# A rebuilt first batch, a new order in each slot, and a pipeline without a loop, in a decoder layer on one core

## The chip, the core and the metric

The kernel runs on one core of a Trainium2 chip. TensorE does the matrix products, VectorE, ScalarE and GpSimd the element-wise work, and SyncE (SP) issues the DMAs. The engines work through their own lists of instructions and meet at semaphores. The metric is the device time of one execution in microseconds, the median of three runs; a profile of one more execution stands beside it.

## What is computed

A decoder layer with three residual blocks, each behind a layer norm, on x of 16 batches x 256 tokens x 128 channels, in float32:

```python
x = layernorm(x + mamba(x))                      # in_proj, conv over 4 tokens, silu, dt/B/C, selective scan with 16 states
x = layernorm(x + cross_attention(x, context))   # 8 heads of 128, against all 16*64 = 1024 context rows
x = layernorm(x + moe(x))                        # 8 experts of width 128, the best 2 of each token
# the scan, for 256 channels and 16 states:  h = dA[t] * h + dBu[t];  y[t] = sum over states of h * C[t]
# attention: scores are spread by 1.5 around their row mean ahead of the softmax
```

## The kernel before

`run_pipeline` (line 86) calls each engine's `iteration(i)` for i = -3 to 17: six calls written out, a hardware loop for i = 3 to 12, and five written out. One iteration has eight slots, h = 0 to 7, and each slot works on several batches at once: attention of batch i (head g = 8i + h - 2 weighs and scores), the scan of batch i+1, the front of batch i+2 (in projection, conv, silu, dt), the experts of batch i-1, and the output of batch i-2. There is no scheduler: each engine runs its list in the order of the source text, and the order of the `if` blocks inside a slot is the order of the work.

*A slot on TensorE* (line 529): `weigh` chunk 2 of the head before, `scores` chunk 0, `rows` (transposes the row maxima of the head two ahead), `queries` of the head three ahead, `weigh` chunk 3, `row_gaps` and `row_sums` of the first half, `scores` 1, `row_gaps` 2nd half, experts' first product, `scores` 2, `weigh` 0, `scores` 3, `row_sums` 2nd half, experts' second product, `weigh` 1. A score chunk is three fp32r products into one of two banks `st` (lines 437 to 439), so chunk c waits until ScalarE's exponential of chunk c-2 (line 679) has read the bank. `weigh` (line 452) is fp32, eight records a chunk, into the one bank `gb`; each pair of heads is drained from it by VectorE (lines 1075 to 1086). Queries and gaps share the bank `gaps`, so ScalarE copies the queries out of it twice (lines 763, 766) before the gaps product (line 466) may start. The products of the front (`in_w` 585 and 619, x projection 601, group mean 551, dt 636), the out projection (579) and the transpose of x1 (541) share one bank `mb` in a fixed cycle.

*The scan.* For each of a batch's 16 states ScalarE makes `da` (line 688, `decay`), GpSimd `db` (line 863, `drive`), both in a ring of four, and VectorE runs `scan` (974) into the one bank `state`, `read_out` (982, times C in place) and `add_state` (988, into `ysum` in SBUF). `SCANS` and `DECAYS` say which states stand in parts 0, 1 and 2 of each slot. GpSimd makes dt of every batch (878, 901, 904), VectorE `step_w` and `step_s` ahead of it (1063, 1067).

*The first batch.* Between iterations -2 and -1 every engine has a block of work on weights: TensorE folds query, key, value and output weights (403, 409), ScalarE copies key parts, VectorE makes shifted weights, low queries, low keys and key pairs (965, 954, 957 to 959), GpSimd splits w1 (930). In iteration -1 TensorE makes the sixteen value products (422), with ScalarE copying each out (674).

Of the kernel before, what the change touches and what calls it, by code (L numbers as in the profile page):

```python
# [7 lines left out]
ALU = mybir.AluOpType  # L8
# [4 lines left out]
I = 256  # L13
CT = I // 128
N = 16
# [19 lines left out]
DECAYS = [(5, None, None), (6, 7, 8), (9, 10, None), (11, 12, 13), (14, None, None), (15, None, None), (None, 0, 1), (2, 3, 4)]  # L35
FIRST = 6
# [20 lines left out]
def value_parts(h):  # L57

    return range(2 * KT * h // FIRST, 2 * KT * (h + 1) // FIRST)

# [42 lines left out]
def decoder(nc, d, out):  # L103
    with ExitStack() as ctx:
# [18 lines left out]
        def outs_bank(j):  # L123
# [82 lines left out]
                                ((0, H), (H, H + CD), (H + CD, H + 2 * CD), (H + 2 * CD, 2 * H + 2 * CD)))  # L206
        rden = sb("rden", [128, 2, QT])
# [30 lines left out]
        front_loaded = sem("front_loaded")  # L238
        others_loaded = sem("others_loaded")
# [53 lines left out]
        ysum_done = sem("ysum_done")  # L293
        y_ready = sem("y_ready")
# [36 lines left out]
        ]  # L331
        other_loads = [
            (ident[:, :], d["ident"]), (ctx_t[:, :], d["ctx_t"]), (wq_t[:, :, :], d["wq_t"]), (wk_t[:, :, :], d["wk_t"]),
# [3 lines left out]
            (w1[:, :], d["w1"]), (w2[:, :, :], d["w2"]),  # L337
        ]
        FRONT, OTHERS = 16 * len(front_loads), 16 * len(other_loads)
# [7 lines left out]
        def _(sp):  # L347
# [3 lines left out]
            def other_weights():  # L351
                for dst, src in other_loads:
# [42 lines left out]
        def _(pe):  # L395
# [3 lines left out]
            def fold():  # L399
                pe.wait_ge(others_loaded, OTHERS)  # L400
# [11 lines left out]
                pe.wait_ge(fold_set, 4)  # L412
# [3 lines left out]

            def first_values(k):

                kt, half = k // 2, k % 2
                if k >= 2:  # L420
# [108 lines left out]
            def iteration(i):  # L529
                jn, jf, js, jx = i + 3, i + 2, i + 1, i - 1  # L530
                for h in range(HEADS):
# [4 lines left out]
                    experts = valid(je) and h in EXPERT_SLOTS  # L536
                    if valid(js) and h == 7:
# [5 lines left out]
                    if at(i, -1) and h < FIRST:  # L543
                        for k in value_parts(h):
                            first_values(k)
                    if valid_head(g - 1):
                        weigh(g - 1, (hd - 1) % HEADS, 2, pairs)
# [690 lines left out]
```

## Time and profile before

| | |
|---|---|
| median of 3 runs | 1404.1 us (1401.92 to 1407.87) |
| profiled execution | 1403.55 us, its span 1401.8 us |
| TensorE busy | 1302.3 us, 93% of the span |
| VectorE busy | 1213.2 us, 87% |
| ScalarE busy | 1017.9 us, 73% |
| GpSimd busy | 626.2 us, 45% |
| mean granted clock of TensorE | 0.962 |
| instructions | 28031 |

Shares are means over the whole span, and products on TensorE are pipelined, so that its busy time holds short waits too. Where an engine waited, for whom, and what ended last, has to be read stage by stage.

### The profile page before, as it was taken

The page shows a single profiled execution, that of the slowest core. Times are in us where ns is not written, and L with a number is a line of the kernel's source. Part 1 is how long each engine was busy: PE and PEld are TensorE (multiplying, and loading weights), DVE is VectorE, ACT ScalarE, POOL GpSimd, SP SyncE. Part 2 cuts the span into 40 slices and gives each one's busy share as a digit, 9 for nine tenths or more (in the row PEclk, how much of TensorE's full clock was granted, in tenths as well). Part 3 has the DMA queues.
Part 4 walks back from the last instruction along what each step waited for, and adds up shares of the span by engine and source line. Part 5 has one row for each costly group of instructions (what it writes and reads, how often), then busy time and mean ns, then how long its engine had stood idle before and what let it go on. Part 6 is the DMA issues. An engine that isn't in the chain of part 4 may idle for free.

```text
span 1401.8 us, 28031 instructions
## 1 busy us (share of the span) xinstructions
PE 1302.3 (93%) x8288; PEld 1116.3 (80%) x8288; DVE 1213.2 (87%) x2925; ACT 1017.9 (73%) x2282; POOL 626.2 (45%) x517
## 2 busy tenths in 40 slices
PE   4455999999999999999999999999999999999996
PEld 2223888889898888889898888989888888888885
DVE  3989799999999999999999999999999999895333
ACT  4455778788778788787878788787877887775542
POOL 2454544544454544554555535444545534540100
PEclk9665999999999999999999999999999999999997
DMA  5122111220212111211212111221112111110000
GB/s 187 38 91 67 55 45 62 69 66 31 73 61 71 61 37 65 67 65 38 64 60 71 61 41 61 67 65 50 62 50 71 61 39 61 65 35 1 5 1 8
DMA packets 32843, 78.83 MB, mean 56 GB/s; under 512 B 3824, under 2 KB 15408, under 8 KB 32784
## 3 DMA queue, kind: packets, MB, share of 16 engines
q1 hardware_dynamic: 32336, 77.90, 16.8%
q8 instruction: 30, 0.49, 0.1%
q10 hardware_dynamic: 448, 0.20, 0.1%
q14 instruction: 29, 0.24, 0.1%
HBM read 75.46 MB, written 2.62 MB: 56 GB/s over the span
## 4 chain that ended last, share of the span: by engine, by line
PE 74%; DVE 16%; issue 6%; ACT 2%; DMA 1%; DVEq 0%; POOL 0%; SPq 0%; ACTq 0%; POOLq 0%
PE gb L452 27%; PE st L437 7%; PE st L438 7%; PE st L439 7%; DVE state L974 5%; PE gaps L466 5%; PE fb L507 4%; PE sums L476 4%; DVE state L982 3%; DVE ysum L988 2%; DVE vz L1025 2%; PE mb L636 1%; PE fb L492 1%; PE gaps L518 1%; PE sums L526 1%
## 5 line engine op out<-in xcount | busy, mean ns | idle before, releaser
L452 PE MATMUL gb<-vals,p_t 128*128 128x128 f32 x4096 | 525.3, 276 | 2.8 <-DVE acc L1086 2.4
L452 PEld LDWEIGHTS gb<-vals,p_t 128*128 128x128 f32 x4096 | 503.0, 192 | 28.6 <-issue 12.3
L863 POOL TENSOR_TENSOR db<-dtu,b_all 128x512 f32<-128x512 f32 x256 | 357.9, 1411 | 74.0 <-DVE state L974 63.5
L974 DVE TENSOR_TENSOR_SCAN state<-da,db 128x512 f32<-128x512 f32 x256 | 335.1, 1309 | 13.0 <-POOL db L863 4.1
L679 ACT ACTIVATE p_t<-st 128x512 f32<-128x512 f32 x512 | 301.9, 591 | 35.0 <-PE st L439 34.2
L888 POOL TENSOR_TENSOR q_lo<-q_all,q_hi 96x256 fp32r<-96x256 f32 x128 | 109.0, 852 | 360.6 <-ACT q_all L766 360.6
L437 PE MATMUL st<-q_hi,key_hi 97*128 97x512 f32 x512 | 230.8, 451 | 9.3 <-ACT p_t L679 9.3
L688 ACT ACTIVATE da<-dt,a_neg 128x256 f32<-128x256 f32 (+1 forms) x512 | 229.5, 500 | 1.4 <-POOL dt L901 1.2
L718 ACT ACTIVATE w<-gaps 128x512 f32<-128x512 f32 x256 | 152.8, 597 | 78.4 <-PE gaps L466 78.4
L438 PE MATMUL st<-q_lo,key_hi 97*128 97x512 f32 x512 | 203.3, 397 | 0.0
L439 PE MATMUL st<-q_hi,key_lo 97*128 97x512 f32 x512 | 202.3, 395 | 0.0
L996 DVE CUSTOM_DVE_ANT_0 larger<-sums,w 128x512 f32<-128x512 f32 x256 | 175.4, 685 | 19.5 <-PE sums L476 19.5
L982 DVE TENSOR_TENSOR state<-state,c_all 128x512 f32<-128x512 f32 x256 | 177.3, 692 | 8.4
L988 DVE TENSOR_TENSOR ysum<-ysum,state 128x512 f32<-128x512 f32 x256 | 175.4, 685 | 7.6
L760 ACT ACTIVATE q_hi<-sums 1x256 fp32r<-1x256 f32 x128 | 48.3, 377 | 136.7 <-PE sums L526 135.8
L466 PE MATMUL gaps<-key_gap,q_hi 96*128 96x512 f32 x256 | 119.2, 466 | 4.9 <-ACT q_all L766 3.9
L439 PEld LDWEIGHTS st<-q_hi,key_lo 97*128 97x128 f32 x512 | 96.6, 189 | 23.0
L437 PEld LDWEIGHTS st<-q_hi,key_hi 97*128 97x128 f32 x512 | 97.8, 191 | 19.6 <-ACT p_t L679 11.7
L438 PEld LDWEIGHTS st<-q_lo,key_hi 97*128 97x128 f32 x512 | 97.9, 191 | 9.2
L476 PE MATMUL sums<-key_sum,q_hi 96*128 96x512 f32 x256 | 104.3, 407 | 0.5 <-DVE mx L996 0.5
L466 PEld LDWEIGHTS gaps<-key_gap,q_hi 96*128 96x128 f32 x256 | 48.5, 190 | 50.9 <-ACT w L718 16.1
L878 POOL TENSOR_TENSOR step_w<-step_e,step_w 128x512 f32<-128x512 f32 x16 | 25.8, 1615 | 124.0 <-DVE step_w L1063 124.0
(147 smaller groups left out, 1897.4 us busy)
## 6 DMA issues: line engine op xcount, KB each, us to landing
b_all<-bc_rows SPq DMA_DIRECT2D x64, 512.0 KB, 3.6
c_all<-bc_rows SPq DMA_DIRECT2D x64, 512.0 KB, 4.9
x_t<-in_x_t SPq DMA_DIRECT2D x16, 128.0 KB, 2.0
x_tok<-in_x SPq DMA_DIRECT2D x16, 128.0 KB, 4.6
out<-out_tok SPq DMA_DIRECT2D x16, 128.0 KB, 1.8
w<-in_w SPq DMA_DIRECT2D x2, 512.0 KB, 9.4
p_t<-in_wq_t SPq DMA_DIRECT2D x1, 512.0 KB, 6.1
p_t<-in_wo SPq DMA_DIRECT2D x1, 512.0 KB, 7.5
```

The source lines that it names most:

```text
L437: mm(st[c % 2][:, :], key_hi[:, ks], hi, start=True, stop=False)
L438: mm(st[c % 2][:, :], key_hi[:, ks], lo, start=False, stop=False)
L439: mm(st[c % 2][:, :], key_lo[:, ks], hi, start=False, stop=True).then_inc(st_full, 1)
L452: m = mm(gb[:, k:k + H], p_t[:, kt, a, 128 * qt:128 * qt + 128], vals[:, kt, 2 * (h // 2) + a, :], start=kt == 0 and k == 0, stop=kt == KT ...
L466: mm(gaps[:, :], q_hi[0:CD, h, 128 * qt:128 * qt + 128], key_gap[:, :], start=True, stop=True).then_inc(gaps_full, 1)
L679: fn(p_t[:, CH * (h % 2) + c, :, :], st[c % 2][:, :].rearrange("p (a q) -> p a q", a=2), ACT.Exp).then_inc(p_ready, 1)
L688: m = fn(da[:, n % RING, ct, t], dt[:, ct, t], ACT.Exp, scale=a_neg[:, ct, n:n + 1])
L863: tt(db[:, n % RING], dtu[:, :, :], b_all[:, n % HALF:n % HALF + 1, :].to_broadcast([128, CT, L]), ALU.mult).then_inc(db_ready, 1)
L974: v.tensor_tensor_scan(state[:, :], da[:, n % RING].rearrange("p c t -> p (c t)"), db[:, n % RING].rearrange("p c t -> p (c t)"), 0.0, ALU ...
L982: v.tensor_tensor(states, states, c_all[:, n % HALF:n % HALF + 1, :].to_broadcast([128, CT, L]), ALU.mult).then_inc(hc_ready, 1)
L988: v.tensor_tensor(ysum[:, :, :], ysum[:, :, :], state[:, :].rearrange("p (c t) -> p c t", c=CT), ALU.add).then_inc(ysum_done, 1)
L996: v.tensor_tensor_reduce(larger[:, KEYS // 2 * qt:KEYS // 2 * (qt + 1)], sums[:, :], spread[:, qt, :], 0.5, LOWEST, ALU.add, ALU.max, mx[: ...
```

## The change

1. *No loop.* `run_pipeline` calls `iteration` for i = -3 to 17 in Python, so all 21 turns are written out, and every wait is on a constant.
2. *First batch.* Batch 0's states alternate between the banks `state` and `fb`, VectorE reads state n-1 out behind the scan of state n, into a ring of eight pieces of `p_t`, and TensorE sums them into `gb` by products with the identity. The skip term is added by one more product, and y is taken from `gb`.
3. *Steps of batch 0.* The three operations on dt run on VectorE (`first_steps`) instead of GpSimd.
4. *Work on weights.* ident, context and w1 are loaded ahead of the other weights and have a semaphore of their own. The blocks between iterations are spread: TensorE's `fold` to slot 4 of iteration -2, ScalarE's high keys and w1 to slots 3 and 2, VectorE's key pairs, low keys and shifted weights to slots 2 and 4, GpSimd's w1 split to slot 3, VectorE's low queries behind y in slot 6 of iteration -1. ScalarE's fold stays where it was.
5. *Batch 1's scans* follow `SECOND_SCANS`: one state each in slots 6 and 7 of iteration -1 and in slots 0 and 1 of iteration 0, then three each in slots 2 to 5.
6. *Order in a slot, for all batches.* TensorE: `queries` (h < 7) ahead of `scores` 0; `weigh` chunk 2 behind `rows`, next to chunk 3; in-projection gates (h = 0) and out projection (h = 6) earlier, x projection (h = 2) ahead of `scores` 1; x2's transposes, router and dt (h = 3) later. ScalarE: two decays first in the slot; exponential 0 ahead of the two query copies; second half of the gaps ahead of exponential 1 in every slot; exponential 3 directly behind exponential 2. VectorE: residual and moments of x1 ahead of the first row maximum, output normalisation and second half of conv last in the slot, logs of silu later. GpSimd: u ahead of the third drive, and small moves.

```diff
+SECOND_SCANS = {(-1, 6): (None, None, 0), (-1, 7): (1, None, None), (0, 0): (2, None, None), (0, 1): (3, None, None), (0, 2): (4, 5, 6), (0, 3): (7, 8, 9), (0, 4): (10, 11, 12), (0, 5): (13, 14, 15)}
+def first_added(h):
+    return [n - 1 for n in SCANS[(h - 1) % HEADS] if n] + [N - 1] * (h == FIRST)
-    for i in (-3, -2, -1, 0, 1, 2):
+    for i in range(-3, B + 2):
         if i == before and prepare:
             prepare()
         iteration(i)
-    with eng.Fori(3, B - 3) as i:
-        iteration(i)
-    for i in (B - 3, B - 2, B - 1, B, B + 1):
-        iteration(i)
...
+            def first_sum(n):
+                pe.wait_ge(hc_ready, n + 1)
+                mm(gb[:, :], ident[:, :], hc_first(n).rearrange("p c t -> p (c t)"), start=n == 0, stop=False).then_inc(ysum_done, 1)
+            def first_skip():
+                pe.wait_ge(skip_ready, 1)
+                mm(gb[:, :], ident[:, :], ysum[:, :, :].rearrange("p c t -> p (c t)"), start=False, stop=True).then_inc(first_summed, 1)
...
# TensorE, iteration(i), slot h
+                    if valid_head(g + LEAD) and h < HEADS - 1:
+                        queries(i, g, h, nh)
...
-                    if valid_head(g - 1):
-                        weigh(g - 1, (hd - 1) % HEADS, 2, pairs)
...
                     if valid_head(g):
                         scores(g, hd, 0)
                     if valid_head(g + 2):
                         rows(g + 2)
+                    if at(i, -2) and h == 7 or at(i, -1) and h <= FIRST:
+                        for n in first_added(h):
+                            first_sum(n)
+                        if h == FIRST:
+                            first_skip()
+                    if valid_head(g - 1):
+                        weigh(g - 1, (hd - 1) % HEADS, 2, pairs)
                     if valid_head(g + LEAD) and h == HEADS - 1:
-                        queries(i, g, h, nh)
-                    if valid_head(g + LEAD) and h < HEADS - 1:
                         queries(i, g, h, nh)
                     if valid_head(g - 1):
                         weigh(g - 1, (hd - 1) % HEADS, 3, pairs)
...
# ScalarE
+                    if valid_head(g):
+                        exp_scores(g, hd, 0)
                     if valid_head(g + LEAD):
                         act.wait_ge(q_full, g + LEAD + 1)
...
# VectorE
+            def first_steps():
+                dve.wait_ge(step_w_ready, 1)
+                v.tensor_tensor(step_w[:, :, :], step_e[:, :, :], step_w[:, :, :], ALU.subtract).then_inc(step_r_ready, 1)
+                dve.wait_ge(step_r_ready, 1)
+                v.tensor_tensor(dt[:, :, :], step_s[:, :, :], step_w[:, :, :], ALU.add).then_inc(dt_ready, 1)
...
+                v.tensor_tensor(dtu[:, :, :], dt[:, :, :], u[:, :, :], ALU.mult).then_inc(dtu_ready, 1)
...
-                if due(past := N * js + n):
+                if at(js, 0):
+                    if n >= 2:
+                        dve.wait_ge(hc_ready, n - 1)
+                elif due(past := N * js + n):
                     dve.wait_ge(ysum_done, past)
...
+                    def read_part(k):
+                        if at(jd, 0) and ns[k] is not None:
+                            if ns[k]:
+                                read_out(0, ns[k] - 1)
+                            if ns[k] == N - 1:
+                                read_out(0, N - 1)
```

## Rows read from the trace of the kernel before

**Rows 1.** The chain of waits from 300 to 470: start us, us, what.
```profile
306.68 1.06 PE mb L636 x4
...
385.52 1.06 PE mb L636 x4
...
464.07 1.06 PE mb L636 x4
```

**Rows 2.** Windows: busy us (instructions) of each engine, then granted clock, DMA share, GB/s.
```profile
29.00:99.90 70.90, 31.49 (x63) 14.77 (x62) 62.24 (x67) 36.93 (x77) 38.01 (x27) 0.66 0.19 61
...
525.10:1075.00 549.90, 543.74 (x3601) 476.26 (x3601) 518.19 (x1275) 437.01 (x988) 272.56 (x224) 1.00 0.18 59
```

**Rows 3.** Waits of one loop turn (603.70 to 682.25): us in total, times, longest us.
```profile
PEld sums L526 <- DVE mx L996: 0.5, 2, 0.3
...
PE st L437 <- ACT p_t L679: 0.7, 1, 0.7
...
PE gb L452 <- DVE acc L1086: 0.2, 1, 0.2
```

**Rows 4.** Timeline of one slot: start us, us, engine, line, operation.
```profile
576.91 1.05 PE L452 MATMUL gb<-vals,p_t 128*128 128x128 f32 x8
...
577.39 0.37 ACT L766 ACTIVATE q_all<-gaps 96x256 f32<-96x256 f32 x1
...
577.91 0.47 PE L466 MATMUL gaps<-key_gap,q_hi 96*128 96x512 f32 x1
...
580.81 1.06 PE L452 MATMUL gb<-vals,p_t 128*128 128x128 f32 x8
...
581.62 0.48 PE L437 MATMUL st<-q_hi,key_hi 97*128 97x512 f32 x1
```

**Rows 5.** Timeline, the row maximum and `rows` of a slot.
```profile
544.39 0.08 DVE L996 DVE_READ_ACCUMULATOR2_ANT mx<- 128x1 fp32r x1
...
546.16 0.31 PE L526 MATMUL sums<-ident_r,mx 128*97 128x128 f32 x2
```

**Rows 6.** Timeline, the steps and first drives of batch 0.
```profile
25.50 0.43 DVE L1063 TENSOR_SCALAR step_w<-step_e 128x512 f32<-128x512 f32 x1 [4.36 <-ACT step_e L840]
...
26.16 1.66 DVE L1067 SCALAR_TENSOR_TENSOR step_s<-step_in,step_l 128x512 f32<-128x512 f32 x1 [0.23 <-ACT step_l L844]
...
30.60 2.49 POOL L863 TENSOR_TENSOR db<-dtu,b_all 128x512 f32<-128x512 f32 x2
...
31.97 2.21 DVE L974 TENSOR_TENSOR_SCAN state<-da,db 128x512 f32<-128x512 f32 x1 [4.14 <-POOL db L863]
```

**Rows 7.** The chain of waits from 20 to 32.
```profile
23.03 6.18 DMA c_all<-bc_rows
```

**Rows 8.** Timeline of VectorE, one state of batch 0.
```profile
83.09 1.23 DVE L974 TENSOR_TENSOR_SCAN state<-da,db 128x512 f32<-128x512 f32 x1
...
84.42 0.70 DVE L982 TENSOR_TENSOR state<-state,c_all 128x512 f32<-128x512 f32 x1
...
85.98 1.23 DVE L974 TENSOR_TENSOR_SCAN state<-da,db 128x512 f32<-128x512 f32 x1
```

**Rows 9.** Timeline of VectorE, key work between two states.
```profile
45.40 1.21 DVE L965 TENSOR_TENSOR vals<-p_t 128x1016 f32<-128x1016 f32 x1
...
50.77 1.22 DVE L974 TENSOR_TENSOR_SCAN state<-da,db 128x512 f32<-128x512 f32 x1
```

**Rows 10.** Timeline of TensorE, fp32 products of 512 columns.
```profile
64.61 5.06 PE L422 MATMUL st<-late,larger 96*128 96x512 f32 x6 [5.31 <-ACT vals L674]
...
70.74 1.13 PE L422 MATMUL st<-late,larger 96*128 96x512 f32 x2 [1.07 <-ACT vals L674]
```

**Rows 11.** Timeline of VectorE, y of batch 0.
```profile
98.66 1.27 DVE L1056 TENSOR_TENSOR y<-ysum,gate 128x512 f32<-128x512 f32 x1
```

**Rows 12.** Timeline of TensorE, first queries and third `rows` of batch 0.
```profile
107.56 0.53 PE L518 MATMUL gaps<-x_hi,wqk_hi 128*96 128x256 f32 x1 [2.38 <-DVE x_lo L1052]
...
135.10 0.58 PE L526 MATMUL sums<-ident_r,mx 128*97 128x128 f32 x2 [2.95 <-DVE mx L996]
```

More of the change, by code:

```diff
@@ L581, in iteration @@
                         m.then_inc(mb_full, 1)
-                    if valid(jf) and h == 0:
-                        pe.wait_ge(mb_drained, front_base(jf) + 1)
-                        for ct in range(CT):
-                            m = mm(mb[:, L * ct:L * ct + L], in_w[:, I + 128 * ct:I + 128 * ct + 128], x_t[:, :], start=True, stop=True)
-                        m.then_inc(mb_full, 1)
-                    if valid_head(g + LEAD) and h == HEADS - 1:
-                        row_gaps(g + LEAD, nh, 1)
-                    if experts and (p == 0 or not last(je)):
-                        expert_hidden(je, p)
-                    if valid_head(g):
-                        scores(g, hd, 2)
-                    if valid_head(g):
-                        weigh(g, hd, 0, pairs)
+                    if valid_head(g + LEAD) and h == HEADS - 1:
+                        row_gaps(g + LEAD, nh, 0)
                     if valid(jf) and h == 2:
@@ L620, in iteration @@
                         m.then_inc(mb_full, 1)
-                    if valid_head(g + LEAD) and h < HEADS - 1:
-                        row_sums(g + LEAD, nh, 1)
+                    if valid(jx) and h == 3:
+                        pe.wait_ge(normed[1], QT * (jx + 1))
+                        if due(past := E * jx):
+                            pe.wait_ge(acc2_added, past)
+                        for qt in range(QT):
+                            m = nc.tensor.transpose(fb[:, 128 * qt:128 * qt + 128], x2[:, qt, :], ident[:, :])
+                        m.then_inc(fb_full, 1)
+                    if valid_head(g + LEAD) and h == HEADS - 1:
+                        row_sums(g + LEAD, nh, 1)
+                    if experts:
+                        if last(je) and p < PAIRS - 1:
+                            expert_hidden(je, p + 1)
+                        expert_outs(je, p)
+                    if valid_head(g):
+                        weigh(g, hd, 1, pairs)
                     if valid(jx) and h == 3:
@@ L627, in iteration @@
                         m.then_inc(fb_full, 1)
-                    if experts:
-                        if last(je) and p < PAIRS - 1:
-                            expert_hidden(je, p + 1)
-                        expert_outs(je, p)
                     if valid(jf) and h == 3:
@@ L1178, in iteration @@
                     add_part(2)
-            run_pipeline(dve, iteration, low_weights)
+                    if valid(jo) and h == 1:
+                        if due(past := 16 * jo):
+                            dve.wait_ge(out_stored, past)
+                        normalise(2, jo, out_tok, acc2)
+                    if valid(jf) and h == 0:
+                        convolve(jf, (2, 3))
+            run_pipeline(dve, iteration)
 _OUT = (B, L, H)
```

316 lines of the change are left out of this document (179 added, 137 removed).

## The prediction

> **What bounds the kernel now.** I read the chain of waits first, then the windows by stage, then the waits and the timeline of single turns of the loop, and last the timeline of the first 150 us.
>
> The chain runs over TensorE, with stretches of VectorE; the windows say where each sets the pace. In the seven loop turns from 525.1 to 1075.0 TensorE is busy 543.74 of 549.90 us at a granted clock of 1.00, and between 29.0 and 99.9 only 31.49 of 70.90 us while VectorE is busy 62.24 [rows 2]. So there are two stages with different limits. In the steady part a batch costs what TensorE costs; in the first 100 us VectorE makes the first batch's scans, and attention can't start without them.
>
> In the steady part the chain passes the dt projection every 78.55 us within the loop (385.52 to 464.07), and 78.84 us where one of the two batches is still written out (306.68 to 385.52) [rows 1]: the loop is not dearer than written-out code. TensorE's named waits in a whole turn are 0.7 us for an exponential and 0.2 us for the drained accumulator [rows 3]. A wait that this view calls busy shows in the timeline: behind eight weighing records a scores product starts after 581.62 - 580.81 = 0.81 us, a gaps product only after 577.91 - 576.91 = 1.00, and that is 0.15 us after ScalarE's second copy of the query ended (577.39 + 0.37) [rows 4]. So TensorE waits some 0.2 us a slot, 1.6 us a batch. All that an order could give back on TensorE is thus about 0.7 + 0.2 + 1.6 = 2.5 us of 78.55.
>
> VectorE has little to spare: 518.19 of 549.90 us, 94% [rows 2]. In a turn `rows` has two waits for the row maximum, 0.5 us together [rows 3]: in two slots of the eight VectorE is late. In the others the maximum has time to spare: it ends at 544.39 + 0.08 = 544.47 and `rows` starts at 546.16 [rows 5].
>
> **The change part by part.**
>
> *First steps on VectorE.* Before, GpSimd makes dt in three operations, and its first drive starts behind them at 30.60 [rows 6]. On VectorE they are element-wise operations of 128x512 like the read, 0.70 us, with a hand-over of up to 0.1 (from 83.09 + 1.23 to 84.42) [rows 8]; step_s and these three end at 26.16 + 4 x 0.77 = 29.2 (26.16 is when the last input, step_l, was there). The copy of C for the first rows lands at 23.03 + 6.18 = 29.21 [rows 7], so no more than that can be had: -1.3 us.
>
> *Scan, read, sum of batch 0.* Before, scan, read and add depend on one another through the one state bank; scan follows scan after 85.98 - 83.09 = 2.89 us [rows 8]. After, the state alternates between two banks, the read trails the scan by one, and TensorE does the add. VectorE alone would then need 1.23 + 0.70 = 1.93 a state, which saves 16 x 0.96 = 15.4 us. The other bound comes from GpSimd. Two drives ran from 30.60 to 33.09 (2.49); a scan that started at 31.97, inside them, lasted 2.21 us, to 34.18 [rows 6]. That is 1.09 us behind the drives, where a scan alone takes 1.23 [rows 8]: it moved on when the drive was over. If scan and drive take turns, a state costs at least 1.23 + 2.49 / 2 = 2.48 us, say 2.50, which saves 16 x 0.39 = 6.2. I take 2.50: the rows show the turns, and every state needs one drive. The Trainium skill ("SBUF — State Buffer", section "SBUF: two separate sides") says why: a VectorE operation with two SBUF inputs and a GpSimd operation hold a shared port pair exclusively, and the later one blocks. By that rule -6.2 stands, without it -15.4; the row agrees.
>
> *Key work out of the way.* Between two batch-0 sums and scans VectorE did shifted weights, low queries and keys from 45.40 to 50.77 [rows 9]: -5.4 us, since three of these pieces now lie ahead of the first scan, in the stretch from 21 to 26 us where VectorE waited for ScalarE (4.36 us idle before 25.50, [rows 6]), and the fourth, low queries, behind y, while TensorE runs the out projection. GpSimd's w1 split moves likewise and no longer holds up drives: -2 us (an estimate: two VectorE-like passes of 1,024 columns, as the shifted weights of 1,016 columns take 1.21, [rows 9]).
>
> *The sum on TensorE.* Seventeen fp32 products of 512 columns. A pair of records, one such product, costs 1.13 us at full clock (70.74) and 5.06 / 3 = 1.69 at half (64.61) [rows 10]. They run beside the scans; on the path lie the last one and the skip product, 2 x 1.13 to 2 x 1.69, and two hand-overs, instead of an add of 0.7. I take +2 us (+1.4 to +3.1).
>
> Before, y starts at 98.66 [rows 11]. Sum of the first batch: -1.3 - 6.2 - 5.4 - 2 + 2 = **-13** (-8 if conv and steps of batch 1 fall into more turns with GpSimd, -22 without turns).
>
> *Batch 1's scans moved.* From the first queries (107.56) to the third `rows` (135.10) three slots take 27.5 us at half clock [rows 12], with seven scans of 2.89 in VectorE's way. After, four of the seven lie later. 4 x 2.89 = 11.6, but TensorE's and ScalarE's own chain then shows in part: some -8 us. But the slots 2 to 5 of batch 0 then hold twelve scans where they held eight: three scans and two maxima as long as a read are 3 x 2.89 + 2 x 0.70 = 10.1 us, against slots of 78.55 / 8 = 9.8 less the experts, some 8.5 to 9: +1.5 a slot, +6. Net **-2** (-8 to +5).
>
> *Order in each slot.* (a) Queries go ahead of the scores, so the copies are ready sooner; but the exponential of chunk 0 is now ahead of them on ScalarE, as a second weighing is ahead of gaps on TensorE. With one operation more on either side I take half of the 0.2 back, -0.8 a batch (0 to -1.6). (b) `rows` now comes some 0.5 us sooner after the sums, as one weighing (0.81 to the next product, [rows 4]) moved behind it and the queries, less than half of that, ahead of it. In the six slots with time to spare (546.16 - 544.47 = 1.69 in the one shown) that is free; in the two late ones TensorE waits 0.5. In one of these VectorE's maximum is itself sooner, as the output's normalisation moves behind it: +0.5 a batch in all. (c) The x projection moves ahead of the first weighing of slot 2, and covers the 0.2 to 0.3 us of the accumulator: -0.3. (d) The 0.7 us for the exponential in slot 1 stays: gaps, silu's three steps, gaps, exponential stand in the same order on ScalarE. DMAs move past nothing: SP's list is the same but for the order of the first weights.
>
> *Written out.* 78.84 against 78.55 [rows 1]: +0.3 for a batch that was in the loop. A slot's register work on the queues vanishes, but no row shows TensorE waiting for it. Order and loop: -0.8 + 0.5 - 0.3 + 0.3 = -0.3 a batch, times 13 batches with full slots: **-4**. Bounds: -2.5 (every wait gone) gives -32; +1.5 (both late slots, no gain, written out) gives +18.
>
> *Tail.* Some fourteen slots without scans gain 0.1: **-1**.
>
> Sum: -13 - 2 - 4 - 1 = -20. The profiled execution took 1403.55 us (span 1401.8), 0.55 under the median of 1404.1: 1403.55 - 20 = **1383.5 us**.
>
> **Rivals.** (1) *The order gives nearly all waits back*: for it, ScalarE is busy only 437 of 550 us [rows 2]; against it, VectorE's 94%. At -2 a batch the sum is 1403.55 - 16 - 26 = 1361.5. (2) *TensorE at half clock is the bound of the first batch*: sixteen value products and seventeen sums at 1.69 are 56 us, more than the scans' 40. For it: the clock of 0.66 in that window [rows 2]. Against it: a TensorE with that much to do is busy, and at full clock they are 37 us. Then the first batch gives -5 instead of -13: 1391.5. (3) *Slower*: the `rows` wait. If in four slots of a batch instead of one TensorE waits 0.5 us for the maximum, and (a) gives nothing, a batch costs 4 x 0.5 + 0.3 = +2.3, times 13 = +30 against the -16 of the rest: 1417.5. It decides from +1.2 a batch on (16 / 13). For it, VectorE's 94%; against it, the spare time of [rows 5]. (4) *The new order costs what the start gives*: +1.2 a batch, 1403. (5) *The loop's turn was dear*: if each of ten turns lost 1 us to its jump, writing out gives -10 instead of +3: 1370.5. The Trainium skill ("Runtime: NRT & Kernel Launch", section "Instruction fetch mechanics") has this rule, a taken branch breaks the sequential prefetch of instructions. The trace speaks against it: the turns are the shorter ones [rows 1].
>
> **How the numbers follow.** Chances: my forecast 0.52, rival 1 0.18, rival 2 0.10, rival 3 0.06, rival 4 0.11, rival 5 0.03. What a measurement here can tell from no change is about 0.5%, 7 us. Faster than 1397 are the forecast, 1, 2 and 5: 0.83; within, rival 4 and a little: 0.11; slower 0.06. The forecast's own range is 1368 to 1396; with rival 1 below and most of rival 4 above, 1350 to 1400 leaves out 2 in 10.
>
> **What would show it.** y of batch 0 at about 86 us instead of 98.66, its scans 2.5 us apart; the third `rows` near 135.10 - 13 - 8 = 114 us instead of 135.10. The dt projection's period 78.2 to 78.3 us. `rows` waiting for the maximum in one or two slots a batch; gaps starting 0.1 us sooner after the weighing. I am wrong if the scans of batch 0 come 1.9 us apart (turns don't hold), if TensorE is still half-clocked and busy when the last read ends, or if the period moves by more than 1 us to either side.

## The result and the profile after

| | before | after |
|---|---|---|
| median of the timed runs | 1404.88 us | 1395.35 us (1395.17 to 1395.52) |
| ratio, 95% interval | | 0.9932 (0.9915 to 0.9949) |
| span of the profiled execution | 1401.8 us | 1393.6 us |

The change takes 9.5 us off, where 20 were forecast. The start gained a little more than forecast, and the steady part, forecast 4 us faster, became some 7 to 10 us slower.

*The start.* VectorE's timeline in the first batch, and TensorE's at the third `rows` (start us, us, engine, line, operation; in brackets the idle time before):

```profile
37.99 1.49 DVE L1046 TENSOR_TENSOR_SCAN state<-da,db 128x512 f32<-128x512 f32 x1
39.39 0.67 DVE L1059 TENSOR_TENSOR p_t<-fb,c_all 128x512 f32<-128x512 f32 x1
40.19 1.43 DVE L1046 TENSOR_TENSOR_SCAN fb<-da,db 128x512 f32<-128x512 f32 x1
41.54 0.67 DVE L1059 TENSOR_TENSOR p_t<-state,c_all 128x512 f32<-128x512 f32 x1
42.34 1.43 DVE L1046 TENSOR_TENSOR_SCAN state<-da,db 128x512 f32<-128x512 f32 x1
...
82.83 0.69 DVE L1150 TENSOR_TENSOR y<-gb,gate 128x512 f32<-128x512 f32 x1 [3.05 <-PE gb L451]
...
111.41 0.47 PE L564 MATMUL sums<-ident_r,mx 128*97 128x128 f32 x2
```

States follow each other after 42.34 - 40.19 = 2.15 us, where [rows 8] had 2.89. y starts 15.8 us sooner than in [rows 11], after 3.05 us of waiting for TensorE's last sums, and the third `rows` 23.7 us sooner than in [rows 12].

*The steady part.* The dt projection, four turns apart (TensorE's timeline), and the windows of the start and of seven turns (columns as in [rows 2]):

```profile
529.73 1.13 PE L685 MATMUL mb<-xn,dt_w 64*128 64x256 f32 x4
...
846.97 0.70 PE L685 MATMUL mb<-xn,dt_w 64*128 64x256 f32 x2
```

```profile
29.00:84.00 55.00, 39.47 (x90) 17.36 (x89) 44.68 (x48) 36.33 (x77) 40.49 (x25) 0.84 0.28 96
530.00:1085.00 555.00, 546.36 (x3598) 478.38 (x3597) 528.26 (x1274) 432.97 (x988) 261.42 (x224) 1.00 0.19 60
```

A batch takes (846.97 - 529.73) / 4 = 79.31 us, against 78.55 in [rows 1]: +0.76, times 13 some 10 us. ScalarE and GpSimd are busy for less than in [rows 2]; VectorE is busy for more, 528.26 us in seven turns against 518.19, though it has no operation more to do. The waits of one turn (609.11 to 688.40; us in total, times, longest us):

```profile
POOL db L918 <- DMA c_all<-bc_rows: 3.4, 1, 3.4
...
PEld sums L564 <- DVE mx L1073: 1.2, 2, 0.7
...
PE st L475 <- ACT p_t L730: 0.7, 1, 0.7
PEld fb L545 <- ACT late L760: 0.5, 1, 0.5
...
PE sums L564 <- DVE mx L1073: 0.2, 1, 0.2
```

Against [rows 3], the exponential's 0.7 is still there and the accumulator's 0.2 is gone; the weight loads' waits for the row maximum, two as before, have grown from 0.5 to 1.2, and now they reach the products (PE, 0.2, which lies within the 1.2); the one for the experts' square has grown from 0.2 to 0.5. A slot from `rows` on (timeline of TensorE and ScalarE):

```profile
611.30 0.31 PE L564 MATMUL sums<-ident_r,mx 128*97 128x128 f32 x2
611.45 2.00 PE L490 MATMUL gb<-vals,p_t 128*128 128x128 f32 x16
611.64 0.38 ACT L814 ACTIVATE q_hi<-sums 1x256 fp32r<-1x256 f32 x1 [0.47 <-PE sums L564]
612.05 0.60 ACT L730 ACTIVATE p_t<-st 128x512 f32<-128x512 f32 x1
612.54 0.37 ACT L819 ACTIVATE q_hi<-gaps 96x256 fp32r<-96x256 f32 x1
612.81 0.38 ACT L822 ACTIVATE q_all<-gaps 96x256 f32<-96x256 f32 x1
...
613.33 0.47 PE L504 MATMUL gaps<-key_gap,q_hi 96*128 96x512 f32 x1
```

Sixteen weighing records were followed by the next product after 1.71 us in the kernel before; here gaps comes after 613.33 - 611.45 = 1.88, in some slots after up to 2.10. The copies stand behind the row's copy and exponential 0 on ScalarE, and so behind `rows`. TensorE still waits some 0.2 us, as in [rows 4], and starts 0.14 us behind the second copy, before 0.15.

**A turn in two stretches.** What carries the rest of this text is a cut through the turn, at the two places where VectorE and TensorE meet. Stretch V runs from the end of the first row maximum behind x1's normalisation, in slot 6, to `rows` in slot 3 of the next turn: there VectorE is practically never idle, and `rows` waits for it in slots 2 and 3. Stretch T is the rest, where TensorE sets the pace. The ends in the kernel after (timelines of TensorE and VectorE), and in the run e7 below, which has the old order in these turns:

```profile
600.58 0.40 PE L477 MATMUL st<-q_hi,key_lo 97*128 97x512 f32 x1
601.23 0.39 PE L564 MATMUL sums<-ident_r,mx 128*97 128x128 f32 x2 [0.26 <-DVE mx L1073]
...
638.10 0.40 PE L514 MATMUL sums<-key_sum,q_hi 96*128 96x512 f32 x1
```

```profile
638.63 0.06 DVE L1072 MEMSET row_mark<- 128x1 f32 x1 [0.25 <-issue]
638.67 0.69 DVE L1073 CUSTOM_DVE_ANT_0 larger<-sums,w 128x512 f32<-128x512 f32 x1
639.28 0.08 DVE L1073 DVE_READ_ACCUMULATOR2_ANT mx<- 128x1 fp32r x1
```

```profile
680.50 0.39 PE L564 MATMUL sums<-ident_r,mx 128*97 128x128 f32 x2 [0.25 <-DVE mx L1073]
```

```profile
635.61 0.08 DVE L1390 DVE_READ_ACCUMULATOR2_ANT mx<- 128x1 fp32r x1
```

```profile
676.50 0.39 PE L483 MATMUL st<-q_hi,key_lo 97*128 97x512 f32 x1
676.72 0.31 PE L570 MATMUL sums<-ident_r,mx 128*97 128x128 f32 x2
```

V is 680.50 - 639.36 = 41.14 us after and 676.72 - 635.69 = 41.03 with the old order. Over the turns the kernel before has 41.04 in V and 37.51 in T, the kernel after 41.15 and 38.18 (medians). So 0.67 us of the loss lies in T, where VectorE itself waits, 0.25 us at 638.63, until TensorE's row sums are done (638.10 + 0.40).

At the late `rows` this is what changed: it starts 0.65 us behind the product before it in slot 3 (601.23 - 600.58), and 0.47 in slot 2 (670.48 - 670.01), where e7 has 0.22 and 0.26 (666.92 - 666.66) and the kernel before 0.23 and 0.25 (614.77 - 614.54, 604.96 - 604.71). So TensorE now loses some 0.6 us a turn there, and before it lost next to nothing. VectorE's stretch has hardly grown; it is `rows` that comes sooner in its slot, as a weighing that stood ahead of it now stands behind. From `rows` in slot 3 to the row sums of slot 6 TensorE takes 638.10 - 601.23 = 36.87 us, and in e7 712.94 - 676.72 = 36.22. The moved weighing (0.81) less the queries that went the other way (some 0.4) would make 0.4 of these 0.65. No run moves this one step alone, so that its share is argued and not shown.

VectorE is busy for longer because some of its operations meet GpSimd's, as here (timeline of both):

```profile
599.07 2.53 POOL L918 TENSOR_TENSOR db<-dtu,b_all 128x512 f32<-128x512 f32 x2 [3.15 <-DMA c_all<-bc_rows]
```

```profile
601.10 1.59 DVE L1046 TENSOR_TENSOR_SCAN state<-da,db 128x512 f32<-128x512 f32 x1
```

The drives end at 599.07 + 2.53 = 601.60 and the scan at 602.69, 1.09 us behind them, instead of 1.23 us after its own start: +0.36. But this scan starts when the maximum for `rows` of slot 3 is done, so it can't delay it. x1's normalisation meets a drive as well, and takes 0.98 us for two pieces where it took 0.60:

```profile
636.25 0.98 DVE L1087 TENSOR_SCALAR x<-res,mean_var,rstd 128x128 f32<-128x128 f32 x2
```

Behind it VectorE still has 0.25 us to wait, and in e10 below the meeting is gone and the period is the same. So these two meetings are not what a batch lost; a third, a scan of 1.36 us in V, can be 0.13 of it at most.

### The profile page after: what moved, and what is told of

Its sections match the earlier page's. It is cut to its first block and busy times, and to the rows that moved or that the text cites. A ratio compares the mean times of both kernels' runs of the same rounds, so it can differ in the third digit from the quotient of the medians.

```text
span 1393.6 us, 25312 instructions
## 1 busy us (share of the span) xinstructions
PE 1316.0 (94%) x8322; PEld 1127.2 (81%) x8322; DVE 1217.9 (87%) x2912; ACT 1010.9 (73%) x2282; POOL 608.2 (44%) x514
## 5 line engine op out<-in xcount | busy, mean ns | idle before, releaser
L490 PEld LDWEIGHTS gb<-vals,p_t 128*128 128x128 f32 x4096 | 505.2, 192 | 17.1 <-ACT p_t L730 0.7
L918 POOL TENSOR_TENSOR db<-dtu,b_all 128x512 f32<-128x512 f32 x256 | 340.9, 1345 | 119.1 <-DMA c_all<-bc_rows 61.1
L730 ACT ACTIVATE p_t<-st 128x512 f32<-128x512 f32 x512 | 294.6, 596 | 37.0 <-PE st L477 33.7
L947 POOL TENSOR_TENSOR q_lo<-q_all,q_hi 96x256 fp32r<-96x256 f32 x128 | 104.6, 817 | 294.7 <-ACT q_all L822 293.5
L475 PE MATMUL st<-q_hi,key_hi 97*128 97x512 f32 x512 | 223.5, 437 | 8.9 <-ACT p_t L730 8.9
L739 ACT ACTIVATE da<-dt,a_neg 128x256 f32<-128x256 f32 (+1 forms) x512 | 226.4, 508 | 2.7 <-DVE dt L1032 2.1
L1059 DVE TENSOR_TENSOR state<-state,c_all 128x512 f32<-128x512 f32 x240 | 166.0, 692 | 6.9
L1065 DVE TENSOR_TENSOR ysum<-ysum,state 128x512 f32<-128x512 f32 x240 | 164.0, 683 | 6.9 <-DVE state L1059 0.5
L514 PE MATMUL sums<-key_sum,q_hi 96*128 96x512 f32 x256 | 107.3, 419 | 1.0 <-DVE mx L1073 0.7
```

The lines of the kernel that those rows point to most:

```text
L475: mm(st[c % 2][:, :], key_hi[:, ks], hi, start=True, stop=False)
L490: m = mm(gb[:, k:k + H], p_t[:, kt, a, 128 * qt:128 * qt + 128], vals[:, kt, 2 * (h // 2) + a, :], start=kt == 0 and k == 0, stop=kt == KT ...
L730: fn(p_t[:, CH * (h % 2) + c, :, :], st[c % 2][:, :].rearrange("p (a q) -> p a q", a=2), ACT.Exp).then_inc(p_ready, 1)
L739: m = fn(da[:, n % RING, ct, t], dt[:, ct, t], ACT.Exp, scale=a_neg[:, ct, n:n + 1])
L918: tt(db[:, n % RING], dtu[:, :, :], b_all[:, n % HALF:n % HALF + 1, :].to_broadcast([128, CT, L]), ALU.mult).then_inc(db_ready, 1)
L1059: v.tensor_tensor(hc_first(n) if at(js, 0) else states, states, c_all[:, n % HALF:n % HALF + 1, :].to_broadcast([128, CT, L]), ALU.mult).t ...
```

## The experiments

Medians in us; the ratio is that to the kernel before on the same chip; period: dt projection to dt projection, the mean of four turns in the steady part; V and T: the two stretches, medians of single turns, so that where turns differ they don't add up to the period.

| run | what it is | median | ratio (95%) | period | V | T |
|---|---|---|---|---|---|---|
| before | | 1404.9 | 1 | 78.55 | 41.04 | 37.51 |
| after | | 1395.4 | 0.9932 (0.9915 to 0.9949) | 79.31 | 41.15 | 38.18 |
| e1 | before, written out | 1409.0 | 1.0028 (1.0014 to 1.0042) | 78.88 | 41.11 | 37.77 |
| e2 | after, old order | 1398.7 | 0.9952 (0.9936 to 0.9967) | 78.87 | 41.11 | 37.77 |
| e3 | e2 with the loop | 1460.6 | 1.0375 (1.0339 to 1.0410) | 86.7 | | |
| e4 | after, copies ahead of exponential 0 | 1410.7 | 1.0047 (1.0025 to 1.0070) | 80.51 | 42.75 | 37.75 |
| e5 | e3, VectorE's code shifted | 1390.8 | 0.9921 (0.9901 to 0.9940) | 78.54 | 41.04 | 37.50 |
| e6 | after, output's normalisation back | 1400.6 | 0.9979 (0.9965 to 0.9993) | 80.03 | 41.37 | 38.14 |
| e7 | new start, old order from i = 1, loop | 1386.4 | 0.9881 (0.9859 to 0.9903) | 78.54 | 41.04 | 37.50 |
| e8 | after, batch 0's states as before | 1405.1 | 1.0018 (1.0008 to 1.0027) | 79.4 | | |
| e9 | e7, queries first | 1472.1 | 1.0473 (1.0453 to 1.0493) | 85.34 | 48.79 | 36.55 |
| e10 | after, deviation's steps back | 1395.7 | 0.9933 (0.9914 to 0.9951) | 79.31 | 40.95 | 38.38 |
| e11 | after, no lists for batch 1 | 1396.2 | 0.9935 (0.9909 to 0.9960) | 79.4 | | |
| e12 | after, row's copy behind | 1415.7 | 1.0078 (1.0057 to 1.0099) | 80.6 | 42.85 | 37.85 |
| e13 | e9, GpSimd waits for a scan | 1420.7 | 1.0098 (1.0081 to 1.0115) | 81.16 | 43.82 | 37.12 |
| e14 | after, TensorE's old order | 1455.9 | 1.0351 (1.0334 to 1.0368) | 83.35 | 43.40 | 39.94 |
| e15 | after, ScalarE's old order | 1421.0 | 1.0097 (1.0079 to 1.0116) | 81.10 | 42.71 | 38.37 |
| e16 | after, VectorE's old order | 1406.9 | 1.0004 (0.9994 to 1.0015) | 80.14 | 41.48 | 38.16 |
| e17 | after with the loop | 1457.7 | 1.0373 (1.0347 to 1.0398) | 86.0 | | |
| e18 | e17, VectorE's code shifted | 1397.3 | 0.9944 (0.9927 to 0.9962) | 79.48 | 41.15 | 38.06 |

**The parts of the change taken apart: e1 to e3, e5, e7.**

e1, the writing out alone:
```diff
-    with eng.Fori(3, B - 3) as i:
-        iteration(i)
+    for i in range(-3, B + 2):
```


> The kernel before with its pipeline written out and nothing else changed. Two theories share the 0.78 us that a batch grew between the two traces (dt projections 78.55 us apart before, 79.33 after). Theory A: writing out costs what the turns that were written out before already showed, 78.84 against 78.55, so +0.3 us for each of ten batches: about +3 us, 1406.5 against 1403.5, and a period of 78.8 to 78.9. Theory B: the whole growth is the writing out: +8 us, a period of 79.3. Theory C, the turn of a loop was dear and writing out gains: the period falls below 78.5 and the time by several us.


The period is 78.88, theory A. The time rose by 3.9: in two of the turns a scan lasted 2.28 us, and these turns took 79.9 to 80.1.

e2, the changed kernel with every engine's old list of steps in a slot:
```diff
-            def iteration(i):      # four engines: the order of the change
+            def iteration(i):      # the order of the kernel before, with the branches of the start
```


> The changed kernel with the order of the steps in each slot put back to that of the kernel before (all engines), still written out, with the new first batch, its steps and the second batch's scans kept. Theory A (the new order costs TensorE some 0.5 us a batch): period 78.8 to 78.9 and about 13 x 0.5 = 6 to 7 us below the changed kernel, some 1389 us. Theory B (the growth is the writing out): period stays at 79.3 and the time at 1395. A third way: the start needs the new order, then y of batch 0 comes later than 82.8 us and the time rises.


The period is that of e1: so of the growth 0.3 us is the writing out and 0.45 the order. The old order puts T back by 0.41 us and V by 0.04. But the time is not 6 us below the changed kernel; it is 3 above, within the intervals: y comes at 85.13 instead of 82.83, the third `rows` at 115.19 instead of 111.41, and some turns again take 1.1 us more. The new order belongs to the start.

e3, e2 with the loop back:
```diff
-    for i in range(-3, B + 2):
+    for i in (-3, -2, -1, 0, 1, 2): ...
+    with eng.Fori(3, B - 3) as i:
+        iteration(i)
+    for i in (B - 3, B - 2, B - 1, B, B + 1): ...
```


> As the run before, with the hardware loop for i = 3 to 12 put back as well: only the rebuilt start is left of the change. Theory A: period 78.55, ten times 0.3 us below the run before, some 1386 us. Theory B: period 78.55 too, and 8 us below the run before. If the moved scans of the second batch or the new start leave something behind in the steady part, the period is above 78.55 in the first turns.


Neither. VectorE's waits at one turn of the loop, and the queue of its instructions on the page (queue: fetches, MB, share):
```profile
DVE state L1050 <- issue: 7.1, 1, 7.1
```
```profile
q14 instruction: 74, 0.61, 0.1%
```
VectorE waits 6.4 to 7.7 us for nothing that the profile shows, at every turn, and the queue fetches code 74 times; in the kernel before 29 times. In the trace two of these fetches lie in each idle stretch, and a third just behind. VectorE's list is 14 instructions shorter up to the first jump back, 1154 against 1168.

e5, e3 shifted:
```diff
+            for k in range(24):
+                v.memset(spare[:, k:k + 1], 0.0)
             run_pipeline(dve, iteration)
```


> The run with the rebuilt start, the old order and the loop again, with 24 memsets of one column added on VectorE ahead of its pipeline, and nothing else. In that run VectorE stood idle for 7.1 us at each turn of the loop with nothing to wait for, and the instruction queue of VectorE fetched 74 times against 29 in the kernel before; its loop began 14 instructions earlier than in the kernel before. Theory A (the loop's code on VectorE lies so that it has to be fetched again at each turn): the 24 instructions shift it back to a good place, the idle time at the turn is gone, the fetches are about 29 again, the period is 78.55 and the time 1387 to 1392 us. Rival (the new start leaves a wait behind in the loop): the padding changes nothing, 1450 to 1465 us.


```profile
q14 instruction: 29, 0.24, 0.1%
```
Theory A: 24 idle memsets take some 64 us off, by the ratios. The idle time is gone and the period is 78.54. Where a loop's code lies decides.

e7, the new order only where it serves the start:
```diff
+            def iteration(i):
+                (iteration_new if isinstance(i, int) and i < 1 else iteration_old)(i)
```


> The changed kernel's order for the turns up to that of batch 0's attention (i below 1), the old order of all engines from i = 1 on, the hardware loop for i = 3 to 12, and 40 memsets on VectorE ahead of the pipeline. If the start's gain is 16 to 17 us and the loss of the change is the order plus the writing out in the steady part: y of batch 0 at 82.8 us, a period of 78.55 in the loop, and 1385 to 1389 us, the fastest so far. If the start's gain shrinks when the old order follows it, 1390 to 1395. If the loop's code lies badly again, above 1440.


1386.4, y at 82.72, a period of 78.54: the fastest version, 0.9881 of the kernel before. The start is worth 16.1 us on the same chip. Order and writing out in the steady part cost the changed kernel 0.9932 - 0.9881 = 0.0051 of 1405, some 7 us (the two ran on different chips, so the ratios are compared; the period alone, 0.77 times 13, says 10).

**The loop in the new order: e17, e18.** The diff of e3 on the changed kernel; e18 adds e5's memsets, 40 of them.


> The changed kernel with the hardware loop for i = 3 to 12 put back, its new order and start kept. If the start alone shifted VectorE's loop code to a bad place, as with the old order: VectorE idles some 7 us at each turn, its instruction queue fetches about 74 times, and the time is 1440 to 1465 us. If not: ten times 0.3 us below the changed kernel, 1391 to 1393 us.

> The same with 40 memsets of one column on VectorE ahead of its pipeline. By the shift of code: no idle time at the turn, 29 fetches, a period of 79.0 (79.33 less 0.3) and 1391 to 1393 us. If the period stays at 79.33, the new order costs 0.8 us a batch even in the loop and the writing out nothing here.


e17 stalls like e3 (74 fetches), e18 doesn't (30). e18's ratio is 0.9944, that of the changed kernel 0.9932, and its usual period 79.1 to 79.2: the loss by the new order is there in the loop too, again in T (38.06). So the writing out, 0.33 us a turn in e1, costs 0.1 to 0.2 here, and it spares the rebuilt start the 62 us of e17.

**The terms of the start: e8, e11.** e8 takes the branches for batch 0 out of `scan`, `read_out` and y; e11 empties both lists.
```diff
-                if at(js, 0):
-                    if n >= 2:
-                        dve.wait_ge(hc_ready, n - 1)
-                elif due(past := N * js + n):
+                if due(past := N * js + n):
```


> The changed kernel with batch 0's states made as in the kernel before: one bank, scan, read in place and add on VectorE, y from the sum in SBUF, GpSimd's start of the sum at its old place; all else of the start (key work spread, steps of dt on VectorE, batch 1's scans) stays. By the prediction (states 2.50 us apart, a sum that costs 2 us): -6.2 + 2 = 4.2 us are lost, y at 87 us and 1399 us. By the trace of the changed kernel (states 2.15 to 2.2 us apart where nothing else is between, 16 x 0.7 = 11 us, less 3 us for the last sums): y at 90 to 92 and 1402 to 1404 us. If drives are the bound however VectorE works: y within 1 us of 82.8 and no change.


y at 90.88: the two banks and TensorE's sum are worth 8.1 us at y, not 4.2, and 12 us of the time by the ratios.
```diff
-SECOND_SCANS = {(-1, 6): (None, None, 0), ...}
+SECOND_SCANS = {}
```


> The changed kernel with batch 1's scans and decays in the slots of all other batches, so without the two lists for the second batch. The prediction took 2 us for these (bounds -8 to +5): 1397 us, the third rows 8 us later (119 instead of 111.4) and 6 of the 8 us given back in slots 2 to 5. If the lists gain more than that, 1400 to 1403; if nothing, 1395.


The third `rows` comes at 119.48, 8.1 us later, and the ratios differ by 0.0003, within the intervals: given back as forecast, and nearly all of it.

**What the order does to TensorE's waits: e4, e12, e9.**
```diff
# e4, ScalarE
+ copies of the query (q_hi, q_all)
  exp_scores(g, hd, 0)
- copies of the query
# e12, ScalarE
- copy of the row (q_hi[CD])
  exp_scores(g, hd, 0)
  copies of the query
+ copy of the row
```


> The changed kernel with one pair of steps swapped back on ScalarE: the two copies of the query stand ahead of the exponential of chunk 0 again. In the trace of the changed kernel gaps starts 2.03 us after rows in most slots, which is rows, ScalarE's copy of the row, exponential 0, two copies, gaps; TensorE's own work between them is 0.147 + 1.706 = 1.85. Theory A (that exponential is what gaps waits for): gaps starts 1.85 to 1.9 us after rows, some 0.2 us a slot less, 1.3 to 1.6 us a batch, period about 77.9, and the time 15 to 20 us below the changed kernel, 1377 to 1381. Rival: the wait only moves on (the exponential is then late for the products of chunk 2 or for the weighing): period 79.0 to 79.4 and 1391 to 1396.

> The changed kernel with ScalarE's copy of the row behind the two copies of the query, and the exponential of chunk 0 still ahead of them. Theory A (four steps of ScalarE behind rows keep gaps waiting): gaps follows the sixteen weighing records after 1.71 to 1.76 us instead of 1.88 to 2.10, 1.2 us a batch on TensorE. If VectorE can follow, period 78.1 and 1380 us; if VectorE sets the pace from slot 6 to slot 2 (theory B), rows of slots 2 and 3 waits that much longer for the maximum, and the period is 79.0 to 80.5, 1391 to 1411 us.


Gaps did come sooner, 1.755 us after the weighing in e4 instead of 1.88 to 2.10, and T fell by 0.43 and 0.33 us. V rose by 1.6 and 1.7. In e4 a scan of slot 2 took 2.99 us beside two GpSimd operations; in e12 the output's normalisation took 2.33 us for its two pieces instead of 0.60. e9 has the largest:
```diff
# e9, TensorE, i >= 1
+ queries(i, g, h, nh)              # ahead of weigh(..., 2, ...)
# e9, ScalarE: the row's copy behind the query's copies
```


> The run with the new start, the old order from i = 1 on, the loop and the 40 memsets, with two steps moved in the turns from i = 1 on: TensorE makes the queries (h < 7) at the start of the slot, ahead of weighing chunk 2, and ScalarE copies the row behind the two copies of the query. So the copies no longer stand behind rows. Theory A (gaps then finds its copies made, and VectorE can follow): 0.2 us less in each of seven slots, the period falls from 78.55 to 77.1 to 77.5 and the time from 1386 to some 1370 to 1374. Theory B (VectorE is the second bound, as in the run with the copies ahead of the exponential, where the gaps came 0.13 to 0.34 us sooner after the weighing and rows then waited 1.0 us for the maximum): the period stays between 78.3 and 79 and the time at 1384 to 1391.


```profile
538.88 3.96 DVE L1363 TENSOR_TENSOR_SCAN state<-da,db 128x512 f32<-128x512 f32 x1
```
```profile
538.54 0.72 POOL L1259 TENSOR_TENSOR q_lo<-q_all,q_hi 96x256 fp32r<-96x256 f32 x1 [3.57 <-ACT q_all L1080]
539.22 1.29 POOL L1288 TENSOR_TENSOR u<-vz,sg 128x512 f32<-128x512 f32 x1
540.47 1.28 POOL L1185 TENSOR_TENSOR db<-dtu,b_all 128x512 f32<-128x512 f32 x1
```
The scan ends at 542.84, 1.09 us behind the third of three GpSimd operations that follow each other without a gap: it got in only after all of them. T fell by 37.50 - 36.55 = 0.95 us, 0.24 in each of some four slots: in these the wait of gaps was real, and theory A right. A second scan, in slot 0, took 3.98 us. V rose by 7.75. Theory B, VectorE as second bound, was right in kind, but no expectation held a loss this large.

**Is it the meeting? e13.**
```diff
+                        pool.wait_ge(scan_done, N * jd + ahead_of + 1)   # first scan of the slot
                         pool.wait_ge(q_all_ready, g + LEAD + 1)
```


> The run with the queries first (period 85.33 us, 1472 us) with one wait more on GpSimd from i = 1 on: its difference of the query (q_lo) waits until the first scan of its slot is done, so that the string of q_lo and the steps behind it no longer begins just ahead of that scan. Theory A (the scans of 3.96 and 3.99 us, each ending 1.08 us behind a string of three GpSimd operations, are the loss): these scans take 1.23 us again, the period falls by at least 5 us to 77.2 to 80, and the time to 1372 to 1405. Rival (the long scans only go with a loss that lies elsewhere, in the order of TensorE and ScalarE): the scans are short and the period stays above 83.


Both long scans of e9 take 1.23 us again, the period falls by 4.2 us, not quite the 5 expected, and the time by some 53, by the ratios: the meetings are the cause of most of e9's loss. But another scan, in slot 7, which took 1.22 us in e9, is caught now (GpSimd's and VectorE's timelines):
```profile
571.30 3.75 POOL L1185 TENSOR_TENSOR db<-dtu,b_all 128x512 f32<-128x512 f32 x3
```
```profile
572.67 3.47 DVE L1366 TENSOR_TENSOR_SCAN state<-da,db 128x512 f32<-128x512 f32 x1
```
It ends at 576.14, 1.09 us behind the third drive. So V stays 2.8 us above that of e7.

**Which step of the order? e6, e10, e14 to e16.** e6 and e10 put one step back, e14 to e16 the whole `iteration` of TensorE, ScalarE or VectorE, as in e2.
```diff
# e6, VectorE, slot 1
+ normalise(2, jo, out_tok, acc2)
  scan_part(2)
  ...
- normalise(2, jo, out_tok, acc2)
# e10, ScalarE, slot 6
- inverse_std(0, js)
  exp_scores(g, hd, 1)
  hidden_relu(je, p)
+ inverse_std(0, js)
```


> The changed kernel with one step moved back on VectorE: the normalisation of the output (slot 1) stands ahead of the third scan of its slot again, not last in the slot. In the trace of the changed kernel SP issues the output 11.3 us after the rows of slot 1 and the load of the rows of B and C for states 12 to 15 behind it, and GpSimd waits 3 us a batch for these; in the kernel before SP issued the output 7.4 us after rows and GpSimd waited 0.2. Theory A (SP's queue is held up by the moved normalisation, and drives, scans, maxima and rows of slots 2 and 3 are late for that): GpSimd's wait for the copy of C falls to about 1 us or less a batch, rows no longer waits 0.3 and 0.5 us in slots 2 and 3, the period falls from 79.33 to 78.7 to 79.0, the time to 1387 to 1391 us. Rival (VectorE has too much to do in these slots wherever the normalisation stands): period 79.2 to 79.5, 1393 to 1397 us.


GpSimd's wait for the copy of C falls from 61.1 to 17.1 us over the run, but the period doesn't fall, and the time rises by some 7 us, by the ratios: the rival, and worse than it. So the late transfer is not shown to cost anything.


> The changed kernel with one step moved back on ScalarE: in slot 6 the two small steps for x1's standard deviation stand behind exponential 1 and the experts' first step again. In the trace of the changed kernel the experts' second product starts 0.3 us late in slot 6, for ScalarE's square that stands behind them and a pair of decays. Theory A: these 0.3 us a batch come back, period 79.0, 1391 us. Rival: x1's normalisation on VectorE is then later by as much, and the maxima behind it: period 79.2 to 79.5, no change.


No change. The experts' product is as late as before, since the moved steps still stand ahead of the square. The normalisation begins later, meets no drive and takes 0.60 us again. Counted from `rows` of its slot it even ends 0.6 us later than in the changed kernel, and nothing is lost by it: V is 0.2 us shorter and T as much longer. So there is room behind it, and its meeting cost nothing.


> The changed kernel with TensorE's order of the kernel before, the other engines as changed. If TensorE's own order is the loss: period 78.9, 1389 us. If VectorE sets the pace through its meetings with GpSimd, the period follows how often these fall together and not TensorE's list: VectorE's busy time of a turn and the period move together, in either direction, between 78.5 and 81.

> The changed kernel with ScalarE's order of the kernel before, the other engines as changed. If ScalarE's order is the loss (exponential 0 ahead of the copies, the two small steps ahead of exponential 1): period 78.9 or less, 1389 us or less. Otherwise period 79.3 or more, 1395 us or more, with VectorE's busy time of a turn moving with it.

> The changed kernel with VectorE's order of the kernel before, the other engines as changed. If VectorE's order is the loss (scans and normalisations that meet GpSimd's drives): its busy time of a turn falls back by 1.2 us to that of the kernel before, the period to 78.9 and the time to 1389 us. Otherwise 79.3 or more, 1395 us or more.


All three are slower than the changed kernel. Put back alone, TensorE's list lengthens V by 2.3 us and T by 1.8, ScalarE's V by 1.6, VectorE's V by 0.3. A mixture of old and new lists has losses of its own, so that these runs don't say to which step the loss of the change belongs.

## Why the prediction was wrong

**The step that failed** is the order in each slot, forecast as "Order and loop: -0.8 + 0.5 - 0.3 + 0.3 = -0.3 a batch, times 13 batches with full slots: -4". A batch became 0.76 us longer, and against e7 the whole costs some 7 us: 11 us off, about what the forecast of 20 missed by. Of the four terms two were wrong.

First, the largest, "I take half of the 0.2 back, -0.8 a batch", was not there: gaps still follows ScalarE's second copy by 0.14 us. ScalarE's copy of the row, which needs `rows`, stands ahead of the query's copies, so that queries made sooner brought nothing.

Second, "the two late ones", +0.5, was the right place, at more than its price: TensorE loses some 0.6 us at `rows`. And the reading under it was not right. The 0.5 us of [rows 3] are waits of the weight loads, beside products that still ran; TensorE had lost next to nothing there, and `rows` was just in time. With nothing for the first term and 0.6 for this one the sum is 0 + 0.6 - 0.3 + 0.3 = +0.6, against 0.76 measured.

What the prediction left out as well is what a gain on TensorE meets. Where the first term did come, in e4, e12 and e9, it counted only in the four slots or so of T, and V grew by more, by 1.6 to 7.75 us. TensorE's waits were added up over eight slots, and "taking turns" was used for the first batch only, where a step that moves in the steady part can bring a VectorE operation beside GpSimd's. The rule cited from the Trainium skill ("SBUF — State Buffer", section "SBUF: two separate sides") speaks for the steady part as much as for the start, and the traces agree with it there in that a scan of 1.23 us, beside GpSimd's operations, took 2.99 in e4 and 3.96 in e9.

**The other steps.** *First steps*: the first scan came at 31.30 instead of 31.97, -0.7 against -1.3; but with the same start it came anywhere from 30.6 (e18) to 32.5 (e17), so that neither number is shown. *Scan, read, sum*: the turns were right, their length not. What scan and drive exclude each other for is less than each one's time: 1.09 us of the scan, as the row used for the argument showed (34.18 - 33.09), and about as much of the drive. 2.15 us a state against 2.50, so that the term with the sum's +2 is -8.1 (e8) and not -4.2. *Key work and w1*: what is left of y's 15.8 is 7.0, forecast 7.4; no run measured it by itself. *The sum on TensorE*: 3.05 us of waiting, in the range of 1.4 to 3.1. *Batch 1's scans*: 8 us at the third `rows`, as forecast, and more than 7 given back, not 6. *Accumulator*: gone, as forecast. *The exponential in slot 1* stays, as forecast. *"DMAs move past nothing"* was wrong: SP issues the output, and behind it the rows for states 12 to 15, only when the normalisation is done, and that moved to the slot's end. GpSimd waits 61.1 us in all for it, where it waited 4.3; but e6 shows no cost. *Written out*: +0.33 a turn in e1, forecast +0.3. The upper bound had a slip: +1.5 times 13 is 19.5, not 18. The tail was not measured by itself.

**The rivals.** That a full order's gain comes (1), that TensorE at half clock bounds the first batch (2: busy 39.5 of 55 us, at a granted clock of 0.84), and that the total is slower (3) did not come about. The slower one named the right place, `rows` waiting for VectorE, at a third of its price. Between forecast and rival 4, "the new order costs what the start gives", lies the result: it costs half. Rival 5, the loop's turn is dear, does not hold for the kernel before, whose turns in the loop are the shorter ones [rows 1]. But that row spoke for this place of the code only: e3 and e17 lose some 7 us at each turn. There the trace agrees with the rule of the Trainium skill ("Runtime: NRT & Kernel Launch", section "Instruction fetch mechanics") that a jump back to code outside the window at hand makes the engine fetch before it goes on: 74 fetches instead of 29.

**What stays open.** Whether a scan gets in after one GpSimd operation, as in the first batch, or after a string of three, as in e9 and e13, is not explained by the traces. Which move of the new order lengthens T was not taken apart; the weighing behind `rows` is the likely one. And no order was found that keeps e9's gain in T (0.95 us) with e7's V.

## What to carry to other kernels

Cut a turn at the waits that end last, and add up gains only within the stretch whose engine sets the pace: a wait removed elsewhere comes back at the next meeting. A step that moves to the far side of such a wait moves into the other stretch, and is then no longer hidden behind the wait. When a step moves in time, look at which operations of VectorE and GpSimd then lie beside each other; an instruction that grew is a sign of it, though no wait shows. Whether it costs anything is another question: look whether its engine waits right behind it, as here, and try it without the meeting, as in e10 and e13. A loop that is free in one kernel can cost 7 us a turn in the next, for 14 instructions less ahead of it: look at the fetches of the instruction queues and at idle time without a releaser after the jump.

## What the runs showed of the hardware

A VectorE operation that meets GpSimd's can be held for several of them: a scan of 1.23 us took 3.96 beside three in a row, and in each such case it ended 1.08 to 1.10 us behind the last (e4, e9, e13, the kernel before and the kernel after). It shows as a longer instruction, not as a wait. And VectorE's loop of 328 instructions turned without a gap (the kernel before, e5, e18) or with some 7 us of one (e3, e17), by where it lay.
